# Adaptive-norm transformer block: layout of the opening transfers, engine of the first norm's power, place of head 0's split

**Profiler page.** One profiled execution on the slowest core, in us unless ns is written; L12 is line 12 of the kernel. 1 busy time (PEld: TensorE's weight loads), 2 busy tenths in 40 slices (PEclk: granted clock), 3 DMA queues, 4 the chain that ended last, 5 costly groups with the idle time before them and its releaser, 6 DMA issues.

```text
span 199.3 us, 3666 instructions; the slowest of 8 cores (197.6 to 199.3 us)
## 1 busy us (share of the span) xinstructions
PE 190.1 (95%) x1196; PEld 170.0 (85%) x1197; DVE 134.1 (67%) x330; ACT 135.5 (68%) x296; POOL 128.2 (64%) x85
## 2 busy tenths in 40 slices
PE   7499999999999999999999999998999999999993
PEld 2347878889999898799999999996899999999992
DVE  2668999777875777756787679966495442524544
ACT  2545769898798899788779878656675465564130
POOL 0002287799979999996887983331499976795000
PEclk9889999999999999999999999999999999999999
DMA  4999981599403004104800020000025656110001
GB/s 133 128 252 376 281 293 61 187 257 297 159 0 105 3 0 149 67 0 139 282 6 0 0 84 0 0 0 3 0 88 181 220 226 233 19 69 0 3 0 53
DMA packets 6914, 21.70 MB, mean 109 GB/s; under 512 B 880, under 2 KB 1392, under 8 KB 6896
## 3 DMA queue, kind: packets, MB, share of 16 engines
q1 hardware_dynamic: 6896, 21.47, 34.4%
HBM read 21.20 MB, written 0.26 MB: 108 GB/s over the span
## 4 chain that ended last, share of the span: by engine, by line
PE 65%; POOL 11%; DMA 7%; SPq 5%; ACT 4%; DVE 3%; issue 3%; DVEq 0%; ACTq 0%; POOLq 0%
PE PS L446 17%; PE PS L448 16%; PE PS L447 16%; DMA raw_o<-wo 7%; PE PS L551 7%; PE PS L537 4%; POOL rot_lo L1249 4%; PE PS L678 3%; POOL rot_f L1276 2%; POOL gu_lo L1249 2%; SPq L382 2%; POOL qk_lo L1249 1%; POOL v_lo L1249 1%; ACT prob L790 1%; PE PS L459 1%
## 5 line engine op out<-in xcount | busy, mean ns | idle before, releaser
L1249 POOL TENSOR_TENSOR gu_lo<-raw_gu,gu_hi 128x768 fp32r<-128x768 f32 x16 | 29.3, 1848 | 7.3 <-ACT gu_hi L717 4.8
L1249 POOL TENSOR_TENSOR rot_lo<-rot_f,rot_hi 128x768 fp32r<-128x768 f32 x14 | 25.8, 1842 | 9.5 <-ACT rot_hi L717 9.4
L1249 POOL TENSOR_TENSOR qk_lo<-raw_qk,qk_hi 128x512 fp32r<-128x512 f32 x15 | 19.6, 1304 | 18.5 <-ACT qk_hi L717 18.5
L1215 DVE SCALAR_TENSOR_TENSOR hv<-PS,w_tok,sil 128x96 f32<-128x96 f32 x64 | 15.7, 311 | 21.4 <-PE PS L448 19.5
L1276 POOL TENSOR_TENSOR rot_f<-cosx,sinx 128x768 f32<-128x768 f32 x14 | 28.1, 2010 | 0.3 <-DVE sinx L1030 0.3
L1026 DVE TENSOR_TENSOR cosx<-PS,rope_sb 128x768 f32<-128x768 f32 x16 | 15.3, 958 | 16.3 <-PE PS L448 16.2
L790 ACT ACTIVATE prob<-PS,negmax 128x256 f32<-128x256 f32 (+1 forms) x31 | 17.6, 574 | 12.0 <-DVE negmax L1037 12.0
L446 PE MATMUL PS<-gu_hi,h_hi 128*128 128x384 f32 x64 | 22.0, 344 | 0.4 <-DVE h_lo L1162 0.4
L448 PE MATMUL PS<-gu_hi,h_lo 128*128 128x384 f32 x64 | 21.7, 339 | 0.0
L447 PE MATMUL PS<-gu_lo,h_hi 128*128 128x384 f32 x64 | 21.6, 338 | 0.0
L446 PE MATMUL PS<-h_hi,qk_hi 128*128 128x256 f32 (+1 forms) x62 | 21.2, 342 | 0.3 <-POOL qk_lo L1249 0.2
(11 more groups left out here) (144 smaller groups left out, 555.3 us busy)
## 6 DMA issues: line engine op xcount, KB each, us to landing
raw_gu<-wgu SPq DMA_DIRECT2D x8, 768.0 KB, 6.7
raw_qk<-wqk SPq DMA_DIRECT2D x7, 512.0 KB, 5.0
raw_d<-wd SPq DMA_DIRECT2D x8, 384.0 KB, 4.1
raw_v<-wv SPq DMA_DIRECT2D x4, 512.0 KB, 11.4
raw_o<-wo SPq DMA_DIRECT2D x4, 512.0 KB, 10.2
xn<-x SPq DMA_DIRECT2D x2, 256.0 KB, 4.2
wcols_sb<-wcols SPq DMA_DIRECT2D x2, 256.0 KB, 6.5
raw_qk<-wqk SPq DMA_DIRECT2D x2, 256.0 KB, 11.5
```

The lines of the kernel that those rows point to most:

```text
L1215: last = nc.vector.scalar_tensor_tensor(hv[:, s % HV, cols], up[:, cols], w_tok[:, t, g * GE + e:g * GE + e + 1], sil[:, s % SIL, cols], A ...
L1249: return nc.gpsimd.tensor_tensor(dst, src, hi.bitcast(F32), ALU.subtract)
```

**Timings so far.**

- time of the profiled execution: 201.05 us
- its span, slowest core: 199.3 us
- lowest of three other timed runs: 201.01 us
- median, highest of them: 217.32 us, 218.15 us
- busy share of PE, DVE, ACT, POOL: 95%, 67%, 68%, 64%
- DMA, mean over the span: 109 GB/s, 21.70 MB in 6914 packets
- granted TensorE clock, mean of each core: 0.991 to 1.000

**Reference program.**

```python
mod = (_silu(L0_c) @ L0_wmod).reshape(L0_c.shape[0], 6, 1, -1)
sa, ca, ga, sb, cb, gb = (mod[:, 0], mod[:, 1], mod[:, 2], mod[:, 3], mod[:, 4], mod[:, 5])
ga = (2 * (ga >= 0) - 1) * jnp.maximum(jnp.abs(ga), 0.25)
gb = (2 * (gb >= 0) - 1) * jnp.maximum(jnp.abs(gb), 0.25)
h = _layernorm(x, axis=-1) * (1 + ca) + sa          # (x - mean) / sqrt(var + 1e-5)
x = x + ga * _L0_attn_ref(h, L0_attn_wq, L0_attn_wk, L0_attn_wv, L0_attn_wo)
h = _layernorm(x, axis=-1) * (1 + cb) + sb
x = x + gb * _L0_ffn_ref(h, L0_ffn_router_w, L0_ffn_w_gate, L0_ffn_w_up, L0_ffn_w_down)
return x
```

**Patch.** The host now stores each opening transfer as a DRAM block of its own: the two halves of `x`, the two pairs of `wcols` for slot 0, `wcols2` for slot 1, and head 0 and head 1 of `wqk` as `wfirst`. What goes to each partition is as large as before. The first norm's `(variance + eps) ** -0.5` is made on GpSimd by an add and a power; the square root activation, its table and VectorE's reciprocal are gone, and ScalarE loads the Silu table at the start. ScalarE splits head 0's weights ahead of the shift and scale instead of behind it. The idle matmuls ahead of the transposes go from 12 to 24, those behind them from 22 to 8.

```diff
--- before.py
+++ after.py
@@ -53,7 +53,7 @@
     STEP_TURNS += [("gu", _g, 0), ("gu", _g, 1), ("d", _g - 1, 0)]
 STEP_TURNS.append(("d", GROUPS - 1, 0))
 LATE = H - 3
-WARM_FIRST, WARM_TURN, WARM_NORM = 12, 22, (1, 2, 0)
+WARM_FIRST, WARM_TURN, WARM_NORM = 24, 8, (1, 2, 0)
 LASTS = [(m, t) for t in LAST_TILES for m in (H - 2, H - 1)]
 OUTS = [(H - 3, 0), (H - 2, 0), (H - 3, 1), (H - 1, 0), (H - 2, 1), (H - 1, 1)]
 
@@ -70,7 +70,7 @@
 BK_OUT = [7, 6]
 
 
-def build(nc, x, xo, c_rows, wcols, wrows, rwT, rope, ident, maskf, wqk, wv, wo, wgu, wd, out):
+def build(nc, x, xo, c_rows, wcols, wcols2, wrows, rwT, rope, ident, maskf, wfirst, wqk, wv, wo, wgu, wd, out):
     ctx = ExitStack()
     with ctx:
         def sb(name, shape, dt=F32):
@@ -136,6 +136,7 @@
         stats = ab("stats", [P, TB, 6])
         meanvar = ab("meanvar", [P, TB, 2])
         rstd = ab("rstd", [P, TB])
+        var_first = ab("var_first", [P, TB])
         c_silu = ab("c_silu", [P, C, P])
         wcols_sb = ab("wcols_sb", [P, 2, 2 * C, M])
         wrows_sb = ab("wrows_sb", [P, C, 2 * M])
@@ -243,7 +244,7 @@
         rstd_ready = sem("rstd_ready")
         dve_step = sem("dve_step")
         var_ready = sem("var_ready")
-        std_ready = sem("std_ready")
+        first_ready = sem("first_ready")
         normed = sem("normed")
         h_turned = sem("h_turned")
         h_dve = sem("h_dve")
@@ -375,11 +376,11 @@
             def load_qk(pair):
 
                 reach(sp, wlo_qk, 2 * (pair - 1))
-                sp.dma_start(raw_qk[:, pair % 2], wqk[pair]).then_inc(ld_qk[pair % 2], 16)
+                sp.dma_start(raw_qk[:, pair % 2], wqk[pair - 1]).then_inc(ld_qk[pair % 2], 16)
 
             def load_head(m):
 
-                sp.dma_start(raw_qk[:, 0, m], wqk[0][:, m]).then_inc(ld_head[m], 16)
+                sp.dma_start(raw_qk[:, 0, m], wfirst[m]).then_inc(ld_head[m], 16)
 
             def load_v(g):
                 reach(sp, wlo_v, C * (g - 1))
@@ -397,18 +398,18 @@
                 reach(sp, wlo_d, g - 1)
                 sp.dma_start(raw_d[:, g % 2], wd[g]).then_inc(ld_d[g % 2], 16)
 
-            sp.dma_start(xn[:, 0:2, :], x[:, 0:2, :]).then_inc(ld_x[0], 16)
+            sp.dma_start(xn[:, 0:2, :], x[0]).then_inc(ld_x[0], 16)
             sp.dma_start(c_both[:, :], c_rows).then_inc(ld_c, 16)
-            sp.dma_start(xn[:, 2:4, :], x[:, 2:4, :]).then_inc(ld_x[1], 16)
+            sp.dma_start(xn[:, 2:4, :], x[1]).then_inc(ld_x[1], 16)
             sp.dma_start(id_f[:, :], ident).then_inc(ld_id, 16)
             for b in range(C):
-                sp.dma_start(wcols_sb[:, 0, 2 * b:2 * b + 2], wcols[:, 0, 2 * b:2 * b + 2]).then_inc(ld_mod[b], 16)
+                sp.dma_start(wcols_sb[:, 0, 2 * b:2 * b + 2], wcols[b]).then_inc(ld_mod[b], 16)
             load_head(0)
             load_v(0)
             sp.dma_start(rope_sb[:, :, 0:T], rope).then_inc(ld_rope, 16)
             load_head(1)
             load_v(1)
-            sp.dma_start(wcols_sb[:, 1], wcols[:, 1]).then_inc(ld_mod2, 16)
+            sp.dma_start(wcols_sb[:, 1], wcols2).then_inc(ld_mod2, 16)
             load_qk(1)
             sp.dma_start(mask[:, :], maskf).then_inc(ld_mask, 16)
             load_o(0)
@@ -803,15 +804,8 @@
                 copy(turned_of(m, t),
                      PS[:, BK_T[t], 0:KEYS[t]].rearrange("p (k q) -> p k q", q=P)).then_inc(pt_out, 1)
 
-            def deviation(n, std, variance):
-                act.wait_ge(var_ready, n)
-                nc.scalar.activation(std, variance, ACT.Sqrt, bias=epsilon[:, :]).then_inc(std_ready, 1)
-
             act.wait_ge(ones_set, 1)
-            load_table(0, ACT.Sqrt)
-            for half in range(2):
-                blocks = slice(2 * half, 2 * half + 2)
-                deviation(half + 1, rstd[:, blocks], meanvar[:, blocks, 1])
+            load_table(0, ACT.Silu)
             act.wait_ge(ld_c, 16)
             nc.scalar.activation(c_row, c_row, ACT.Silu).then_inc(silu_c, 1)
             nc.scalar.activation(c_silu[:, :, :], c_both[:, M:M + C].unsqueeze(2).to_broadcast([P, C, P]),
@@ -823,12 +817,12 @@
                 return nc.scalar.activation(dst, src, ACT.Identity, bias=mod[:, o + b:o + b + 1],
                                             scale=mod[:, o + C + b:o + C + b + 1])
 
+            split_qk(0)
             act.wait_ge(cols_ready, 2)
             act.wait_ge(h_turned, 1)
             shift_scale(h_f[:, 0], PS[:, BK_H[0], :], 0, 0).then_inc(h_act, 1)
             act.wait_ge(h_act, 1)
             copy(h_hi[:, 0], h_f[:, 0]).then_inc(hhi_done, 1)
-            split_qk(0)
             act.wait_ge(h_dve, 1)
             copy(h_hi[:, 1], h_f[:, 1]).then_inc(hhi_done, 1)
             for c in range(C):
@@ -949,11 +943,8 @@
                 ins.then_inc(dve_step, 1)
                 dve.wait_ge(dve_step, chain[0])
 
-            def inverse_deviation(n, dst):
-                dve.wait_ge(std_ready, n)
-                settle(nc.vector.reciprocal(dst, dst))
-
             def norm(half):
+                dve.wait_ge(first_ready, half + 1)
                 for j in range(2 * half, 2 * half + 2):
                     nc.vector.tensor_scalar(xn[:, j, :], xn[:, j, :], meanvar[:, j, 0:1], rstd[:, j:j + 1],
                                             ALU.subtract, ALU.mult).then_inc(normed, 1)
@@ -996,7 +987,6 @@
             for half in range(2):
                 moments(half)
             for half in range(2):
-                inverse_deviation(half + 1, rstd[:, 2 * half:2 * half + 2])
                 norm(half)
             dve.wait_ge(silu_c, 1)
             dve.wait_ge(ld_mod[0], 16)
@@ -1285,14 +1275,25 @@
                                         rinv[:, m % 2, t:t + 1].to_broadcast([P, KEYS[t]]),
                                         ALU.mult).then_inc(scaled_last, 1)
 
+            def first_deviation(half):
+                blocks = slice(2 * half, 2 * half + 2)
+                pool.wait_ge(var_ready, half + 1)
+                nc.gpsimd.tensor_tensor(var_first[:, blocks], meanvar[:, blocks, 1], epsilon[:, :].to_broadcast([P, 2]),
+                                        ALU.add).then_inc(var_padded, 1)
+                pool.wait_ge(var_padded, half + 1)
+                nc.gpsimd.tensor_tensor(rstd[:, blocks], var_first[:, blocks], minus_half[:, :].to_broadcast([P, 2]),
+                                        ALU.pow).then_inc(first_ready, 1)
+
             def inverse_deviation(t):
                 pool.wait_ge(var_ready, 3 + t)
                 nc.gpsimd.tensor_tensor(var_eps[:, t:t + 1], meanvar2[:, t, 1:2], epsilon[:, :],
                                         ALU.add).then_inc(var_padded, 1)
-                pool.wait_ge(var_padded, t + 1)
+                pool.wait_ge(var_padded, 2 + t + 1)
                 nc.gpsimd.tensor_tensor(rstd2[:, t:t + 1], var_eps[:, t:t + 1], minus_half[:, :],
                                         ALU.pow).then_inc(rstd_ready, 1)
 
+            for half in range(2):
+                first_deviation(half)
             pool.wait_ge(wlo_qk, 1)
             pool.wait_ge(wlo_v, C)
             low_qk(1)
@@ -1357,11 +1358,13 @@
     qk = np.stack([wk, wq], 0).reshape(2, C, P, H // 2, 2, D)
     cols = wmod.T.reshape(6, M, M)
     same = {
-        "wcols": cols[[SA, CA, SB_, CB]].reshape(2, 2, C, P, M).transpose(3, 0, 2, 1, 4).reshape(P, 2, 2 * C, M),
+        "wcols": cols[[SA, CA]].reshape(2, C, P, M).transpose(1, 2, 0, 3),
+        "wcols2": cols[[SB_, CB]].reshape(2, C, P, M).transpose(2, 1, 0, 3).reshape(P, 2 * C, M),
         "wrows": halves(wmod).reshape(P, C, 6, M)[:, :, [GA, GB]].reshape(P, C, 2 * M),
         "rwT": halves(rw.T),
         "ident": np.eye(P, dtype=np.float32),
-        "wqk": qk.transpose(3, 2, 4, 1, 0, 5),
+        "wfirst": qk[:, :, :, 0].transpose(3, 2, 1, 0, 4),
+        "wqk": qk[:, :, :, 1:].transpose(3, 2, 4, 1, 0, 5),
         "wv": by_group(wv.reshape(M, H * D), H // VG),
         "wo": wo.reshape(H // VG, VG, D, M).transpose(0, 2, 1, 3),
         "wgu": gu.transpose(3, 2, 1, 0, 4),
@@ -1372,7 +1375,7 @@
         b, part = divmod(core, PARTS)
         keys, mine, rope, mask = tables(part)
         cores.append({
-            "x": x[b][keys].reshape(TB, P, M).transpose(1, 0, 2),
+            "x": x[b][keys].reshape(2, TB // 2, P, M).transpose(0, 2, 1, 3),
             "xo": x[b][mine].reshape(QT, P, M).transpose(1, 0, 2),
             "c_rows": np.concatenate([np.broadcast_to(c[b], (P, M)), c[b].reshape(C, P).T], 1),
             "rope": rope,
@@ -1383,7 +1386,8 @@
 
     import concourse.bacc as bacc
     nc = bacc.Bacc("TRN2", target_bir_lowering=False, num_devices=CORES)
-    names = ["x", "xo", "c_rows", "wcols", "wrows", "rwT", "rope", "ident", "maskf", "wqk", "wv", "wo", "wgu", "wd"]
+    names = ["x", "xo", "c_rows", "wcols", "wcols2", "wrows", "rwT", "rope", "ident", "maskf", "wfirst", "wqk", "wv", "wo",
+             "wgu", "wd"]
```

**Effect.** Change in run time: -1.0%.

The changed kernel takes 199.06 us (median of six runs, 198.65 to 200.21). Against the kernel before the ratio is 0.9896, with a 95% interval of 0.9862 to 0.9931: 1.0% faster, and clear of the noise. The median of all six runs of the kernel before, 210.02 us, is no measure of this, since it holds executions of up to 218.96 us in a slower state of the chip; the ratio leaves them out.

A forecast was written before the change was run, and what follows sets the result against it. The prediction took data transfers to bound the opening: 2.5 us less from the layout, about 2.2 us left after the 0.63 us split and the vanished 0.82 us wait. From 201.05 us it expected 198.8 us, between 196.3 and 201.6 us.

The forecast's parts named there:

- 2.2 us of gain: Whole kernel: what should be left of the 2.5 us from faster opening transfers, taking 201.05 us to 198.8 us.
- the wait of 0.82 us that disappears: Opening, VectorE: its 0.82 us wait for the second pair of modulation columns was to disappear.
- That data bounds the opening, so that the transfers' gain reaches the end nearly whole: Opening: data, not the norm, sets its length; TensorE has hardly a gap behind it, so the gain survives nearly whole.
- The slow stretch speeds up: Transfers from 5 to 10 us: contiguous layout lifts 128 GB/s to the next stretch's 255 GB/s, 2.5 us less.
- Head 0's split ahead of the shift was to cost ScalarE 0.63 us: Opening, ScalarE: head 0's weight split, now ahead of the shift, costs 0.63 us there.
- The norm's power on GpSimd about even, the table load worth a few tenths: First norm: GpSimd power gives about nothing; moving the 1.28 us Silu table load saves VectorE only a few tenths.
- The way to the other side: Opening: layout changes nothing, head 0 lands at 13.94 us, shift waits behind its split, projection about 1 us later: 202.2 us.

**Why the time came out close and the reasoning did not hold.**

The change makes the kernel 1.0% faster (ratio 0.9896, interval 0.9862 to 0.9931) because two limits of the opening were taken away together: slow transfers of the modulation columns, and a block of 22 idle matmuls that TensorE had to finish before head 0's projection. That block took 4.91 us at the full granted clock, and, in the kernel with the blocks alone, 5.68 to 6.60 us on the seven cores whose clock fell. The numbers that show it, as ratios to the time of the kernel before: the contiguous blocks alone gave 1.0008 (0.9979 to 1.0038), the idle matmuls alone 0.9987 (0.9959 to 1.0014), both together 0.9861 (0.9829 to 0.9893), and the changed kernel with the old idle matmuls 1.0041 (1.0025 to 1.0058).

- **The time.** The prediction gave 198.8 us from 201.05 us; measured were 199.06 us. Its 2.2 us of gain met 2.10 us in the mean span of the cores, but that is luck in good part: the reason it gave wasn't sufficient, the transfers won more than it said and less of it arrived. Nor do its own terms give 2.2 us: 2.5 us from the faster stretch, less 0.63 us for the earlier split, plus the wait of 0.82 us that disappears, are 2.7 us.
- **That data bounds the opening, so that the transfers' gain reaches the end nearly whole: the step that failed.** It read the waits of ScalarE and took TensorE for free. The slowest core's first projection started at 15.29 us, as the idle block of 22 ended, 0.72 us after head 0's high part was ready; on another core 2.7 us after it. With the blocks alone head 0 was split at 12.65 us and the projection still began at 16.04 us. The count of idle matmuls, a line of the diff, had no term in the sum, and without it the gain is 0 (ratio 1.0041 with the rest of the change in place). Nor did the gain reach the end nearly whole: head 0's weights were there 3.54 us sooner on the slowest core, the first value matmul began 2.30 us sooner, since the norm, the columns and the shift had become the path.
- **The slow stretch speeds up.** Right in direction and too small in size: it was put at 255 GB/s from 5 to 10 us and was 302. That transfers which read a part of a longer row lose rate is shown for the columns only. With the columns alone back in one array, read 2 KB at a step of 8 KB, the rate was 111 GB/s and the ratio 1.0023. The second half of x, 2 KB at a step of 4 KB before, was taken up no sooner as a block: at 6.03 to 7.30 us over the cores, and at 5.45 to 7.31 us with the columns as slow as before, against 5.68 to 6.63 us before. Head 0's weights, also 2 KB at a step of 4 KB before, weren't tried alone.
- **On that the Trainium skill, DMA: Bandwidth & Descriptors, section "Latency and other measured facts",** has a row on HBM row pitch: copies whose rows lie a large power of two apart lose rate, and laying tiles out contiguously is one cure. The cure agrees with this case (128 to 302 GB/s), but the page's row is of copies within HBM, with 207 GB/s at a pitch of 512 KiB and 103 at 4 MiB, and here the loss stands at 8 KB, in loads (111 GB/s). The page calls its mechanism an inference; no run here tests one.
- **Head 0's split ahead of the shift was to cost ScalarE 0.63 us.** On the slowest core it cost nothing: the weights were there at 10.40 us, and the shift began at 11.01 us, when VectorE had just finished the columns it needs (10.97 us). On another core the columns were ready at 10.15 us and the shift began at 11.00 us, behind the split, and TensorE idled 1.14 us. What the split costs thus hangs on when head 0 lands; with the split left behind the shift and the root on ScalarE, beside the blocks and the new idle matmuls, the mean first value matmul was at 15.03 us instead of 15.16 us.
- **The norm's power on GpSimd about even, the table load worth a few tenths.** Right that it is small. The power took 0.75 us on GpSimd and VectorE idled 0.59 us for it. With root and split left as before, blocks and idle matmuls gave the whole gain, so these parts gave nothing that can be measured.
- **The way to the other side** was that the layout changes nothing, head 0 lands as late as before, and the shift waits behind its split. The layout did change the rate, so it didn't come. But the chain is real: with the columns alone back in one array, the columns for the shift were ready at 10.04 us, head 0's split began at 13.07 us, the shift at 13.61 us and the projection at 15.17 us, and the kernel lost its gain (ratio 1.0023).

**What to carry to other kernels.**

Idle matmuls that bridge a wait are part of the path as soon as the wait gets shorter: TensorE takes them in order, so after any change that brings data earlier, look at what stands directly ahead of the first real matmul and cut the idle block to the new wait. Count it at the lower clock: the same 22 took up to 7.06 us here instead of 4.91 us. Two limits in parallel hide each other in experiments with one part; try the parts together before one of them is given up. Where DMA engines are busy and the rate is low, look at the step between the rows that are read, here 8 KB, and try storing what is read at once as one block.

**What was not expected of the hardware.**

- The same idle block of 22 matmuls took 4.91 us on four cores of the kernel before and 5.60 to 6.33 us on the other four, whose granted clock was 0.79 to 0.86 from 10 to 15 us; in the changed kernel with 12 and 22 idle matmuls put back it took up to 7.06 us at 0.56. Ahead of the transposes TensorE had idled for 1.68 to 2.69 us on these four, and for 1.02, 1.14, 1.31 and 1.78 us on the four that kept a clock of 1.00; a longer idle stretch goes with the loss, but the two groups overlap, so its length alone doesn't tell which core loses. The Trainium skill, TensorE: Matmul & The Clock Gate, section "What's actually happening", names two states of the clock, 1.2 and 2.4 GHz; that agrees with 8 idle matmuls in 1.89 us on most cores and in 3.62 us on one whose stretch had a clock of 0.53.
- An idle block that is too short has a price as well: with slow columns and 8 idle matmuls TensorE stood still for 3.60 us, and the clock from 15 to 20 us was 0.50, on real matmuls this time. With 12 idle matmuls ahead of the transposes instead of 24, and 8 behind, the clock fell on seven of eight cores.
- With the same packets and bytes, and DMA engines busy for 0.92 and 1.00 of the time, reading the columns 2 KB at a step of 8 KB instead of as blocks cut the rate of the stretch from 302 to 111 GB/s on the slowest cores. Busy DMA engines didn't mean a full rate.
